# A transformer kernel with loops written out, values placed by ScalarE, and reordered passes

## The chip, the cores and the metric

The kernel runs on one core of a Trainium2 chip. The metric is the device time of one execution in microseconds (us). A core has TensorE (PE, with its weight loads as PEld), VectorE (DVE), ScalarE (ACT), GpSimd (POOL) and SyncE (SP). Each runs its own instruction stream; the streams meet only at semaphores, which the code increments with `then_inc` and waits for with `wait_ge`. All times are us unless marked ns.

## The reference

Two layers work on `x` of 64 x 64 x 128; every sum is a residual. What matters, with the weights' setup left out:

```python
# L0 cross attention: self attention, cross attention and ReLU FFN, three layer norms (stage A)
x = x + _L0_xattn_ref(_layernorm(x), ctx, ...)
# L0 ffn: 16-head causal attention, then mixture of experts (stages B and E)
hn = layernorm(x); q, k, v = split(hn @ in_proj_w.T + in_proj_b)          # head size 8
attn = softmax(where(causal, q k^T / sqrt(8), -inf)) v
x1 = x + attn @ out_proj_w.T + out_proj_b
hn2 = layernorm(x1); rp = softmax(hn2 @ router_w.T)                       # 8 experts
topw, topi = top_k(rp, 2); gates = sum(one_hot(topi) * topw)
y = sum_e gates_e * (gelu(hn2 @ w1[e]) @ w2[e])                           # 128 -> 256 -> 128
# L1 cross attention, 16 heads, queries from x, keys and values from ctx (stage C)
x = x + (softmax(q k^T / sqrt(8) + mask * -1e9) v) @ wo + bo
# L1 ffn: bitlinear 128 -> 512, gelu, bitlinear 512 -> 128 (stage C)
#   bitlinear: ternary weights, rows rounded to 8 bits by their absolute maximum
```

## The kernel before

All rows lie in SBUF as 32 tiles of 128 rows. They are worked in `NG` = 8 groups of 4 tiles (`GT` = 4; a group is 512 rows, that is 8 sequences of 64, two to a tile, one in each half of the 128 partitions). There are four stages, in order of time in the profile: A (L0 cross attention, 0 to about 260), B (heads and routing, to 580), E (experts, 587 to 751) and C (L1, to the end). The order on each engine is written by hand, engine by engine; there is no scheduler.

**B and C** are pipelines over groups: `b_pass(f)` and `c_pass(f)` exist on each engine. In pass f the heads of group f are worked, what follows the heads is done for group f - 1, and norm, queries, keys, values and the first two score units are made for group f + 1. A group has four score units k = 0 to 3 (16 heads in blocks). For a unit TensorE makes scores in PSUM, VectorE takes the row maximum and subtracts it (`dve_shift`, L851 and L853), TensorE transposes the result (`pe_probs_T`, L1317), ScalarE takes the exponential (`act_exp`, L631), TensorE multiplies by the values (`pe_attend`), and VectorE divides (`dve_attended`). Then the results are turned (`pe_turn`, L1345) and projected (`pe_out`). Keys are copied with a mask for heads (`act_keys`, L622). In B, passes 2 to 5 are a loop (`Fori`) and passes 0, 1, 6, 7 and 8 are written out; in C, passes 1 to 6 are a loop.

Values need a layout in which a tile's two sequences stand in separate columns. Before, ScalarE writes the transposed rows twice, each sequence's 64 columns two times over (`kv_twice`, L697 in B, L764 in C); TensorE multiplies 8 blocks of it by the value weights, in two halves of 4; and VectorE multiplies each half by `value_mask` (`dve_values`, L843), which blanks what belongs to the other sequence.

**Routing** in B: VectorE takes the softmax, the two best experts and their gates (`b_route`), TensorE ranks the rows (`b_rank`), VectorE makes a row's slot (`b_place`, L1004 to L1008), POOL scatters rows with their gate into the slots (`b_send`, indirect DMAs), from `xg`, which ScalarE fills (`doubled`).

**E**: rows sorted by expert stand in `PAIRS` = 36 pairs of tiles. `x_step(k)` is one step of a pipeline: on TensorE `x_down(k - 3)`, `x_tokens(k)` (transposes, L1582), `x_hidden_T(k - 2)` (L1599), `x_up(k - 1)`. Each tile has an expert number in the table `expert_i`; TensorE's sequencer loads it into a register, checks its range, and addresses the weights `e_w1` and `e_w2` by it. `experts(first, count)` loads the numbers of `count` pairs in one instruction (L1574): 14 registers ahead of steps 0 to 7, 12 at the head of each of the 7 loop rounds of 4 steps, and 6 ahead of the last three steps.

**C's start**: POOL gathers each row's two expert outputs and adds them (`y_added` issues four gathers of L575, `y_there` waits for them, `x2_ready` sets the mark `seen`, L584). VectorE's statistics of a group (L825) wait for that mark. POOL also takes the powers for the norms (`pool_rstd`, L399) and adds biases.

Of the kernel before, what the change touches and what calls it, by code (L numbers as in the profile page):

```python
# [21 lines left out]
P = 128  # L22
# [45 lines left out]
def build(nc, io, out):  # L68
    with ExitStack() as ctx:
# [99 lines left out]
        kv_twice = carve([P, G // SEQ, 2, SEQ])  # L169
# [28 lines left out]
        xg = carve([P, 2, GT, ROW])  # L198
        chosen = sb("chosen", [P, 2, GT, NE])
# [61 lines left out]
        HEADS = "twice q k q_out km v vs s sub p_T ex pv at a_T a_out o"  # L261
        H = sems("h", HEADS)
        B = sems("b", "first_in others_in v2 rs2 hn yb h_T src x1 res n_T h2 lg ex chain stored")
        R = sems("r", "picks step ranked index doubled sent totalled counted laid spread row_index moved yp_in yp_T yp")
# [35 lines left out]
        def _(sp):  # L300
# [23 lines left out]
            with sp.Fori(0, rounds - 1) as i:  # L324
                sp.wait_ge(A["ctx_T"], (i + 1) * NS)
                context_in(i + 1)
                x1_out(i)
# [9 lines left out]
            with sp.Fori(0, NG) as i:  # L337
# [19 lines left out]
            with sp.Fori(0, PAIRS // 2) as i:  # L357
# [9 lines left out]
            with sp.Fori(0, NG - 2) as i:  # L367
# [39 lines left out]
        def _(gp):  # L407
# [45 lines left out]
            with gp.Fori(0, NG // NS - 1) as i:  # L453
                for s in range(NS):
                    pool_rstd(gp, L0, (i + 1) * NS + s, small_first((i + 1) * NS + s))
            with gp.Fori(0, NG // NS) as i:
# [45 lines left out]
            def b_send(n, k):  # L502

                gp.wait_ge(R["doubled"], n + 1)
                gp.wait_ge(R["index"], n + 1)
                gp.tensor_tensor(out=slot_seen[:, k, :], in0=slots_now[:, k, :], in1=slots_now[:, k, :], op=ALU.add)
                for t in range(GT):
                    gp.indirect_dma_start(out=xs_dram, out_offset=bass.IndirectOffsetOnAxis(ap=slot_i[:, k, t:t + 1], axis=0),  # L508
                                          in_=xg[:, k, t, :].bitcast(I32), in_offset=None).then_inc(R["sent"], 16)

            def b_pass(f, at):
                if 2 <= at:
                    b_send(f - 2, 1)
                if 1 <= at <= NG:
                    pool_rstd(gp, L2, f - 1, small2)
                if 1 <= at < NG:
                    gp.wait_ge(B["x1"], f)
                    b_bias(f)
                if 1 <= at <= NG:
                    if at >= 2:  # L520
# [3 lines left out]
                if at + 2 < NG:  # L524
                    b_norm(f + 2, True)
                if 1 <= at <= NG:
                    b_send(f - 1, 0)
# [6 lines left out]
            b_pass(0, 0)  # L534
            b_pass(1, 1)
            with gp.Fori(0, NG - 4) as i:
                b_pass(i + 2, 3)
            for f in range(NG - 2, NG + 2):
                b_pass(f, f)

            gp.wait_ge(R["row_index"], 2)
            gp.wait_ge(R["sent"], NG * 2 * GT * 16)
# [11 lines left out]
            def c_pass(f):  # L554
                if f + 1 < NG:
                    pool_rstd(gp, L1, NG + f + 1, small)
                if 1 <= f:
                    pool_rstd(gp, L2, NG + f - 1, small2)
                    gp.wait_ge(C["x3"], f)
                    if f < NG:  # L560
                        c_bias(f)
                    if f >= 2:
                        gp.wait_ge(C["out"], (f - 1) * GT)
                    gp.tensor_tensor(out=x3b[:, :, :], in0=x1[:, :, :], in1=row_vec[:, 4:5, :].to_broadcast([P, GT, D]), op=ALU.add).then_inc(C["x3b"], 1)
                if f + 2 < NG:
                    y_added(f + 2, 0)
                    y_there(f + 2, 0)
                    y_added(f + 2, 1)
                    x2_ready(f + 2)
# [18 lines left out]
            gp.wait_ge(E["stored1"], PAIRS // 2 * 16)  # L588
            gp.wait_ge(C["first_in"], 16)
# [34 lines left out]
        def twice(bank):  # L624
# [1208 lines left out]
```

## Time and profile before

| | us |
|---|---|
| median of 3 runs | 1204.33 (1201.97 to 1213.52) |
| profiled execution, its own time | 1197.33 |
| its span | 1195.6 |
| busy: PE / PEld / DVE / ACT / POOL | 846.3 / 610.7 / 638.7 / 469.7 / 400.5 |

The page's head counts what each engine was busy in the span; TensorE is busy for 71% of it. PEclk is the clock that TensorE was granted, as a share of full speed. A timeline's row has start, duration, engine, line, operation, tiles, and in brackets the idle time ahead of it with the engine and line that ended it; "issue" means that nothing visible ended it. PEldq is TensorE's sequencer.

### The profile page before, as it was taken

Reading aid. Unit: us, or ns where it says so; the run is one execution under the profiler, and the core shown is the slowest. Engines: PE = TensorE matmul, PEld = TensorE weight load, DVE = VectorE, ACT = ScalarE, POOL = GpSimd, SP = SyncE. Lnnn points to the kernel's source line nnn. Section 1 sums busy time; section 2 is a strip of 40 time slices with the busy share of each in tenths; the row PEclk is TensorE's granted clock in tenths of the full one; section 3 lists DMA queues with packets and bytes.
Section 4 is the critical chain, followed back from the end, with each engine's and each line's share of the span. In section 5 each row is a group of like instructions: output and inputs, shape, how many; then the busy total and the mean of one; then the engine's idle time right before and its main releaser. Section 6 shows DMA issues by size and latency. Waiting matters only on the chain.

```text
span 1195.6 us, 17215 instructions
## 1 busy us (share of the span) xinstructions
PE 846.3 (71%) x5354; PEld 610.7 (51%) x5363; DVE 638.7 (53%) x1902; ACT 469.7 (39%) x872; POOL 400.5 (34%) x479
## 2 busy tenths in 40 slices
PE   4879687928888798882375767128877778877752
PEld 3654365416655666662265656115645555555441
DVE  5561456145665656663432333204767666767665
ACT  5655665534434554432011101023534435355232
POOL 5240124021143334333653531534425415321100
PEclk9979797967887877885588878658968778688775
DMA  9000100040000000001122211411111111010000
GB/s 296 5 1 1 35 0 0 0 106 1 9 29 16 18 20 27 28 28 36 46 70 53 68 48 45 106 22 23 14 27 18 26 26 18 22 14 17 9 1 18
DMA packets 44696, 40.23 MB, mean 34 GB/s; under 512 B 5424, under 2 KB 37232, under 8 KB 44528
## 3 DMA queue, kind: packets, MB, share of 16 engines
q1 hardware_dynamic: 31088, 26.34, 7.7%
q0 software_dynamic: 13568, 13.40, 5.8%
q8 instruction: 21, 0.34, 0.1%
q14 instruction: 19, 0.16, 0.0%
HBM read 24.35 MB, written 15.37 MB: 33 GB/s over the span
## 4 chain that ended last, share of the span: by engine, by line
PE 36%; issue 24%; DVE 21%; POOL 12%; ACT 4%; DMA 2%; DVEq 0%; POOLq 0%; another core or an unknown queue 0%; ACTq 0%; SPq 0%
PE banks L1270 29%; POOL xs_scratch L508 4%; DVE mx L851 3%; PE banks L1317 3%; DVE arena L853 2%; POOL small_a L399 2%; POOL x_all L575 2%; ACT arena L609 1%; PE banks L1599 1%; DVE arena L843 1%; POOL arena L463 1%; DVE arena L864 1%; DVE am L1182 1%; PE banks L1345 1%; DVE stats L825 1%
## 5 line engine op out<-in xcount | busy, mean ns | idle before, releaser
L1270 PE MATMUL banks<-arena 128*128 128x128 f32 (+1 forms) x2304 | 279.2, 393 | 9.7 <-DVE arena L864 6.7
L1270 PEld LDWEIGHTS banks<-arena 128*128 128x128 f32 (+1 forms) x2304 | 215.9, 196 | 66.8 <-issue 42.2
L1270 PE MATMUL banks<-arena,w_t 128*128 128x512 f32 x272 | 141.5, 637 | 7.5 <-ACT arena L666 2.5
L631 ACT ACTIVATE arena<-banks 128x512 f32<-128x512 f32 x128 | 70.3, 601 | 156.4 <-PE banks L1317 156.4
L1270 PE MATMUL banks<-e_w,arena 128*128 x432 | 91.0, 359 | 47.6 <-issue 45.2
L575 POOL DMA_INDIRECT x_all<-y_scratch,yp_i x64 | 100.1, 1564 | 61.7 <-DMA x_all<-x_scratch 32.1
L1317 PE MATMUL banks<-ident,arena 128*128 128x128 f32 x512 | 83.3, 320 | 40.8 <-DVE arena L853 40.8
L1270 PEld LDWEIGHTS banks<-e_w,arena 128*128 128x128 f32 x432 | 73.0, 228 | 62.0 <-issue 58.1
L851 DVE TENSOR_REDUCE mx<-banks 128x16 f32<-128x1024 f32 x64 | 78.1, 1220 | 39.3 <-PE banks L1270 38.2
L1270 PE MATMUL banks<-w_t,arena 128*128 128x128 f32 x512 | 81.4, 311 | 23.4 <-DVE arena L843 13.5
L1317 PEld LDWEIGHTS banks<-ident,arena 128*128 128x128 f32 x512 | 69.9, 166 | 49.2 <-DVE arena L853 46.0
L1270 PEld LDWEIGHTS banks<-w_t,arena 128*128 128x128 f32 x512 | 72.9, 217 | 42.4 <-DVE arena L843 18.5
L547 POOL DMA_INDIRECT arena<-xs_scratch,row_i x72 | 68.0, 944 | 76.1 <-DVE arena L1104 59.6
L399 POOL TENSOR_TENSOR rstd<-var_e,minus_half 128x4 f32<-128x4 f32 x16 | 16.4, 1025 | 217.3 <-DVE var_e L837 217.3
L853 DVE TENSOR_TENSOR arena<-banks,mx 128x1024 f32<-128x1024 f32 x64 | 78.3, 1224 | 2.2
L1357 PE MATMUL banks<-ident,arena 128*128 128x128 f32 x256 | 46.6, 319 | 45.5 <-ACT arena L609 30.2
L1345 PE MATMUL banks<-ident,arena 128*128 128x128 f32 x192 | 31.9, 291 | 57.7 <-ACT arena L609 44.1
L745 ACT ACTIVATE arena<-banks 128x512 f32<-128x512 f32 x34 | 20.3, 597 | 133.4 <-PE banks L1270 133.4
L1270 PEld LDWEIGHTS banks<-arena,w_t 128*128 128x128 f32 x272 | 47.6, 202 | 46.7 <-issue 23.1
L508 POOL DMA_INDIRECT xs_scratch<-arena,slot_i x64 | 62.4, 975 | 19.8 <-issue 19.8
L1357 PEld LDWEIGHTS banks<-ident,arena 128*128 128x128 f32 x256 | 35.5, 164 | 63.6 <-ACT arena L609 35.6
L1101 DVE COPY arena<-arena 128x2 f32<-128x2 f32 x36 | 8.2, 228 | 107.9 <-PE banks L1582 107.9
(229 smaller groups left out, 1343.9 us busy)
## 6 DMA issues: line engine op xcount, KB each, us to landing
y_scratch<-arena SPq DMA_DIRECT2D x36, 128.0 KB, 2.1
x_scratch<-arena SPq DMA_DIRECT2D x8, 256.0 KB, 2.3
x_scratch<-arena SPq DMA_DIRECT2D x16, 128.0 KB, 2.2
arena<-in_ctx SPq DMA_DIRECT2D x8, 256.0 KB, 2.9
out<-arena SPq DMA_DIRECT2D x8, 256.0 KB, 2.3
x_all<-x_scratch SPq DMA_DIRECT2D x2, 896.0 KB, 9.2
arena<-xs_scratch,row_i POOLq DMA_INDIRECT x72, 2.6
e_w<-in_L_ffn_w SPq DMA_DIRECT2D x1, 1024.0 KB, 8.1
```

Of the source, the lines that this page charges most:

```text
L399: gp.tensor_tensor(out=at[4], in0=at[3], in1=minus_half[:, :], op=ALU.pow).then_inc(L["rs"], 1)
L508: gp.indirect_dma_start(out=xs_dram, out_offset=bass.IndirectOffsetOnAxis(ap=slot_i[:, k, t:t + 1], axis=0), in_=xg[:, k, t, :].bitcast(I3 ...
L547: gp.indirect_dma_start(out=gx[:, n % GBUF, t, :].bitcast(I32), out_offset=None, in_=xs_dram, in_offset=bass.IndirectOffsetOnAxis(ap=row_i ...
L575: gp.indirect_dma_start(out=x_all[:, t, :], out_offset=None, in_=y_dram, in_offset=bass.IndirectOffsetOnAxis(ap=yp_i[:, k * TILES + t:k * ...
L631: act.activation(pr_T[:, k % 2, g, :, :, :], banks[:, 2 * (k % 2) + g, :].rearrange("p (r u k) -> p r u k", r=2, u=2), ACT.Exp).then_inc(H ...
L745: act.activation(hr[:, par, :, :], banks[:, 2 + par, :].rearrange("p (t f) -> p t f", t=2), ACT.Gelu).then_inc(E["hr"], 1)
L851: dve.reduce_max(of_unit(mx, k), unit_scores(k), X).then_inc(H["sub"], 1)
L853: dve.tensor_tensor(out=unit_probs(k), in0=unit_scores(k), in1=of_unit(mx, k).unsqueeze(2).to_broadcast([P, 16, SEQ]), op=ALU.subtract).th ...
L1270: return pe.matmul(dst, lhsT, rhs, start=start, stop=stop, skip_group_check=True)
L1317: last = pe.transpose(bank_tiles(2 * c + g)[:, 2 * pair + u, :], pr[:, c, g, pair, 2 * u:2 * u + 2, :].rearrange("p j k -> p (j k)"), iden ...
L1345: last = pe.transpose(bank_tiles(bank)[:, t, :], tiles[:, t, :], ident[:, :])
L1357: last = pe.transpose(bank_tiles(2 * s + bank)[:, t, :], tiles[:, t, :], ident[:, :])
```

## The change

It has five parts.

1. Every `Fori` on every engine becomes a Python `for`: all passes stand in the program, and waits are for constants.
2. Values: four matmuls from the transposed rows themselves, one increment of `h_v`, and `act_values`: four ScalarE copies of 64 partitions each that place each sequence's half into `vs`, across partition halves where needed. `kv_twice`, `twice` and `dve_values` go.
3. B's passes are written in another order on TensorE, VectorE, ScalarE and POOL. The gates are kept in `best` and copied to `xg` in `b_place`, behind waits for the sends of the group before. POOL sends both halves of a group together.
4. E: `experts` becomes `expert(n, t)`, a load of one register: one in front of `x_tokens(k)`, one behind `x_up(k - 1)`.
5. C: POOL sums group 0 alone before its mark, then group 1, then 2; `c_pass(f)` sums group f + 3. VectorE takes group 1's statistics ahead of the first shift. Passes are written in another order on all engines.

The diff, cut to its core:

```diff
+        def act_values(act, H, f, bank):
+            act.wait_ge(H["v"], f + 1)
+            for j in range(2):
+                for b in range(2):
+                    act.activation(vs[SEQ * j:SEQ * j + SEQ, :, :, VB * b + HD * j:VB * b + HD * j + HD],
+                                   bank_tiles(bank)[SEQ * b:SEQ * b + SEQ, :, :].rearrange("p t (n e) -> p t n e", e=VB)[:, :, :, HD * j:HD * j + HD], ACT.Copy).then_inc(H["vs"], 1)
...
-                act.activation(kv_twice[:, :, :, :], twice(6), ACT.Identity, bias=col("ln1b"), scale=col("ln1w")).then_inc(H["twice"], 1)
...
-            with dve.Fori(0, NG - 4) as i:
-                b_pass(i + 2, 3)
+            dve_shift(dve, H, 0, 0)
+            for f in range(NG + 1):
+                b_pass(f)
...
                 if nxt:
-                    dve_values(dve, H, f + 1, 0, 5)
-                    dve_values(dve, H, f + 1, 1, 5)
+                    dve_shift(dve, H, f + 1, 0)
                 if prev:
                     b_place(f - 1)
...
-            def experts(first, count):
-                _, of = nc.values_load_multi_w_load_instructions(expert_i[0:1, bass.ds(first * 2, count * 2)], engines=[mybir.EngineType.PE], min_val=0, max_val=NE - 1)
+            def expert(n, t):
+                return pe.value_load(expert_i[0:1, 2 * n + t:2 * n + t + 1], min_val=0, max_val=NE - 1)
...
+            def x_step(k):
+                if 3 <= k:
+                    x_down(k - 3, (k + 1) % 2, of.pop(k - 3))
+                if k < PAIRS:
+                    of[k] = [expert(k, 0)]
+                    x_tokens(k, k % 2, k % GBUF, (k // GBUF + 1) * 32)
+                if 2 <= k < PAIRS + 2:
+                    x_hidden_T(k - 2, k % 2)
+                if 1 <= k < PAIRS + 1:
+                    x_up(k - 1, (k + 1) % 2, of[k - 1])
+                if k < PAIRS:
+                    of[k].append(expert(k, 1))
...
             gp.wait_ge(C["first_in"], 16)
-            y_added(0, 0)
+            y_sum(0)
             gp.wait_ge(C["others_in"], 16)
-            y_added(1, 0)
-            y_there(0, 0)
-            y_added(0, 1)
-            y_there(1, 0)
-            y_added(1, 1)
-            x2_ready(0)
             pool_rstd(gp, L1, NG, small)
             c_bias(0)
-            x2_ready(1)
+            y_sum(1)
+            pool_rstd(gp, L1, NG + 1, small)
+            y_sum(2)
```

The order at three places follows. In it ISA and REGISTER_ALU stand for register work and checks of the sequencer.

TensorE in E, before: the end of a loop round (the last two up matmuls of `x_up`), the loop's branch, the load of 12 registers and their checks, and the next step's first down matmul.

```order
L1270 ISA [waits e_hr,e_hx]
L1270 MATMUL banks<-e_w1,arena 128x256
L1270 ISA
L1270 MATMUL banks<-e_w1,arena 128x256
L1630 REGISTER_ALU
L1630 COMPARE_AND_BRANCH
L1574 TENSOR_LOAD expert_i
L1574 ISA x12
L1270 ISA [waits e_y,e_hrT]
L1270 MATMUL banks<-e_w2,arena 128x128
```

After: the same place between two steps, from behind the up matmuls over the four down matmuls to the second load; the token transposes follow.

```order
L1553 TENSOR_LOAD expert_i
L1553 ISA x2
L1257 REGISTER_ALU [waits e_y,e_hrT]
L1257 MATMUL banks<-e_w2,arena 128x128
L1257 ISA
L1257 MATMUL banks<-e_w2,arena 128x128
L1257 REGISTER_ALU
L1257 MATMUL banks<-e_w2,arena 128x128
L1257 ISA
L1257 MATMUL banks<-e_w2,arena 128x128
L1553 TENSOR_LOAD expert_i
L1553 ISA x2
```

The load of a round has become one load behind the up matmuls and another between the down matmuls and the token transposes of every step (L1553).

TensorE at the end of a pass of B, before: keys (`h_twice` counts the doubled rows), half of the values, the turn, unit 0's scores, the other half of the values. Unit 1's scores and the ranks follow.

```order
L1270 MATMUL banks<-arena,w_t 128x512 [waits h_twice]
L1538 ISA
L1270 MATMUL banks<-w_t,arena 128x128 [waits h_twice,h_at]
L1270 MATMUL banks<-w_t,arena 128x128 x3
L1345 MATMUL banks<-ident,arena 128x128 [waits h_at]
L1345 MATMUL banks<-ident,arena 128x128 x3
L1270 MATMUL banks<-causal,fold 128x512 [waits h_km,h_q_out]
L1270 MATMUL banks<-causal,fold 128x512
L1270 MATMUL banks<-arena 64x256 x8
L1487 ISA
L1270 MATMUL banks<-w_t,arena 128x128 [waits h_twice,h_vs]
L1270 MATMUL banks<-w_t,arena 128x128 x3
```

After, first the place of the queries and keys, between the attends of units 2 and 3:

```order
L1257 MATMUL banks<-arena 128x128 [waits h_ex]
L1257 MATMUL banks<-arena 128x128
L1257 MATMUL banks<-arena,w_t 128x512 [waits b_src,b_chain]
L1257 MATMUL banks<-arena,w_t 128x512
L1257 MATMUL banks<-arena 128x128 [waits h_ex,h_vs,h_at]
```

and then, behind unit 3's attend: unit 0's scores, the values, unit 1's scores, the turn, the first row of the ranks.

```order
L1257 MATMUL banks<-causal,fold 128x512 [waits h_km,h_q_out]
L1257 MATMUL banks<-causal,fold 128x512
L1257 MATMUL banks<-arena 64x256 x8
L1257 MATMUL banks<-w_t,arena 128x128 [waits h_at]
L1257 MATMUL banks<-w_t,arena 128x128 x3
L1257 MATMUL banks<-causal,fold 128x512 x2
L1257 MATMUL banks<-arena 64x256 x8
L1331 MATMUL banks<-ident,arena 128x128 [waits h_at]
L1331 MATMUL banks<-ident,arena 128x128 x3
L1257 MATMUL banks<-picks,earlier 128x32 [waits r_picks,h_q_out]
```

Keys moved ahead of the last attend, unit 0's scores ahead of the values, and the turn behind the scores.

VectorE at the end of a pass of B, before: four value masks (L843), then the slots; two more copies, the branch and the next pass's first shift (L851) follow.

```order
L843 TENSOR_TENSOR arena<-banks,value_mask 128x2x8x16 [waits h_v]
L843 TENSOR_TENSOR arena<-banks,value_mask 128x2x8x16
L841 REGISTER_ALU
L843 TENSOR_TENSOR arena<-banks,value_mask 128x2x8x16 [waits h_v]
L843 TENSOR_TENSOR arena<-banks,value_mask 128x2x8x16
L1004 TENSOR_TENSOR place<-banks,region 128x32 [waits r_ranked]
L874 REGISTER_ALU
L1005 TENSOR_TENSOR placed<-chosen,place 128x64 [waits r_step]
L874 REGISTER_ALU
L1006 TENSOR_REDUCE slots_now<-placed 128x8 [waits r_step]
L874 REGISTER_ALU
L1007 CAST slot_i<-slots_now 128x8 [waits r_step]
```

After: the last attended unit, the first shift of the next group (L843 in this program), the slots with the copy of the gates from `best` (L1000, in the row's name the arena), then unit 1's shift.

```order
L852 RECIPROCAL rc<-banks 128x16 [waits h_pv,r_step]
L856 TENSOR_TENSOR arena<-banks,rc 64x128 [waits h_at]
L856 TENSOR_TENSOR arena<-banks,rc 64x128
L843 TENSOR_REDUCE mx<-banks 128x16 [waits h_s]
L845 TENSOR_TENSOR arena<-banks,mx 128x1024 [waits h_sub]
L994 TENSOR_TENSOR place<-banks,region 128x32 [waits r_ranked]
L995 TENSOR_TENSOR placed<-chosen,place 128x64 [waits r_step]
L996 TENSOR_REDUCE slots_now<-placed 128x8 [waits r_step]
L1000 COPY arena<-best 128x8 [waits r_step]
L1001 CAST slot_i<-slots_now 128x8
L1002 COPY slots<-slots_now 128x2x4
L843 TENSOR_REDUCE mx<-banks 128x16 [waits h_s]
```

The value masks are gone, the first shift stands ahead of the slots, and unit 3's division behind the routing.

## Rows read from the trace of the kernel before

**Rows 1.** The head of the page: span and instructions.
```profile
span 1195.6 us, 17215 instructions
```

**Rows 2.** Windows of B, E and C: length, each engine's busy us, granted clock.
```profile
414.00:485.00 71.00, 59.63 (x440) 44.45 (x440) 46.02 (x143) 32.40 (x62) 29.15 (x40) 0.81 0.08 23
...
587.00:751.00 164.00, 114.13 (x642) 97.99 (x642) 56.76 (x144) 21.49 (x36) 64.68 (x69) 0.81 0.22 56
...
980.00:1027.00 47.00, 36.79 (x254) 25.55 (x255) 31.83 (x81) 21.11 (x36) 17.71 (x15) 0.79 0.13 22
```

**Rows 3.** Timeline of TensorE's weight loads in E (start, us).
```profile
642.59 0.97 PEld L1270 LDWEIGHTS banks<-e_w,arena 128*128 128x128 f32 x8 [0.48 <-issue]
...
643.47 0.25 PEld L1582 LDWEIGHTS banks<-ident,arena 128*128 128x128 f32 x2
...
645.32 0.97 PEld L1270 LDWEIGHTS banks<-e_w,arena 128*128 128x128 f32 x8 [0.45 <-issue]
...
653.90 1.78 PEld L1270 LDWEIGHTS banks<-e_w,arena 128*128 128x128 f32 x8 [6.30 <-issue]
```

**Rows 4.** Line L1574 on TensorE's sequencer: durations ns, then starts.
```profile
L1574 PEldq TENSOR_LOAD <-expert_i x9: 1508/3081/3123, 576.5 to 740.9; - x9
...
L1574 PEldq FUSED_REGOPS  x14: 146/146/165, 578.1 to 581.8; - x14
...
L1574 PEldq TENSOR_LOAD <-expert_i x1: 1535/1535/1535, 576.5 to 576.5; - x1
...
L1574 PEldq TENSOR_LOAD <-expert_i x1: 1508/1508/1508, 740.9 to 740.9; - x1
```

**Rows 5.** Dispatch of a step's last waits, L1580 and L1605, in E.
```profile
L1580 PEldq EVENT_SEMAPHORE  x1: 51/51/51, 643.0 to 643.0; - x1
...
L1605 PEldq EVENT_SEMAPHORE  x1: 51/51/51, 643.7 to 643.7; - x1
```

**Rows 6.** Timeline of TensorE over one pass of B.
```profile
449.42 1.15 PE L1270 MATMUL banks<-w_t,arena 128*128 128x128 f32 x8 [0.88 <-DVE slots_now L1006]
...
452.48 1.97 PE L1317 MATMUL banks<-ident,arena 128*128 128x128 f32 x8 [1.91 <-DVE arena L853]
...
478.84 0.39 PE L1270 MATMUL banks<-causal,fold 64*128 64x512 bf16 x2 [1.24 <-ACT arena L622]
...
480.87 1.16 PE L1270 MATMUL banks<-w_t,arena 128*128 128x128 f32 x8 [0.61 <-DVE arena L843]
```

**Rows 7.** Timeline of VectorE in B: first shifts of passes.
```profile
413.40 1.23 DVE L851 TENSOR_REDUCE mx<-banks 128x16 f32<-128x1024 f32 x1 [0.34 <-issue]
...
484.68 1.23 DVE L851 TENSOR_REDUCE mx<-banks 128x16 f32<-128x1024 f32 x1
...
520.48 1.22 DVE L851 TENSOR_REDUCE mx<-banks 128x16 f32<-128x1024 f32 x1
```

**Rows 8.** ScalarE by line in B, 414 to 485.
```profile
L697 ACT ACTIVATE arena<-banks,cols 128x1024 f32<-128x1024 f32 x2 | 2.4, 1224 | 0.0
...
L635 ACT ACTIVATE arena<-banks 128x512 f32<-128x512 f32 x2 | 1.2, 604 | 0.0
```

**Rows 9.** Timeline of POOL, end of E and start of C.
```profile
756.82 1.60 POOL L575 DMA_INDIRECT x_all<-y_scratch,yp_i  x1 [32.12 <-DMA x_all<-x_scratch]
...
821.42 1.61 POOL L575 DMA_INDIRECT x_all<-y_scratch,yp_i  x1 [0.15 <-issue]
...
840.47 0.10 POOL L584 MEMSET seen<- 128x1 f32 x1 [1.90 <-DMA x_all<-y_scratch,yp_i]
```

**Rows 10.** Timeline of VectorE, start of C.
```profile
786.24 0.87 DVE L825 BATCH_NORM_STATS2 stats<-x_all 128x6 f32<-128x128 f32 x4 [26.61 <-POOL seen L584]
...
812.19 1.23 DVE L851 TENSOR_REDUCE mx<-banks 128x16 f32<-128x1024 f32 x1 [2.67 <-PE banks L1270]
```

**Rows 11.** Timeline of VectorE in C: the last sum of two passes.
```profile
978.50 1.12 DVE L1232 SCALAR_TENSOR_TENSOR arena<-banks,am,arena 128x128 f32<-128x128 f32 x4 [4.45 <-PE banks L1270]
...
1026.13 1.13 DVE L1232 SCALAR_TENSOR_TENSOR arena<-banks,am,arena 128x128 f32<-128x128 f32 x4 [4.46 <-PE banks L1270]
```

More of the change, by code:

```diff
@@ L323, in _ @@
                 sp.dma_start(dst, src).then_inc(W["c_in"], 16)
-            with sp.Fori(0, rounds - 1) as i:
+            for i in range(0, rounds - 1):
                 sp.wait_ge(A["ctx_T"], (i + 1) * NS)
@@ L336, in _ @@
             x2_view = x2_dram.rearrange("(s r j) d -> r s j d", s=SEQ, r=2)
-            with sp.Fori(0, NG) as i:
+            for i in range(0, NG):
                 sp.wait_ge(B["res"], i + 1)
@@ L356, in _ @@
             y_tiles = y_dram.rearrange("(t p) d -> p t d", p=P)
-            with sp.Fori(0, PAIRS // 2) as i:
+            for i in range(0, PAIRS // 2):
                 for par in range(2):
@@ L366, in _ @@
             c_context_in(1)
-            with sp.Fori(0, NG - 2) as i:
+            for i in range(0, NG - 2):
                 sp.wait_ge(C["ctx_T"], i + 2)
@@ L452, in _ @@
                 pool_rstd(gp, L0, s, small_first(s))
[L453 removed]
+            for i in range(0, NG // NS - 1):
                 for s in range(NS):
                     pool_rstd(gp, L0, (i + 1) * NS + s, small_first((i + 1) * NS + s))
[L456 removed]
+            for i in range(0, NG // NS):
                 def rstd_of(place):
@@ L638, in _ @@
         def _(act):
-            with act.Fori(0, NG // NS) as i:
+            for i in range(0, NG // NS):
                 def apply(place, tile, out):
@@ L734, in _ @@
             act_keys(act, H, 0, 0, 6)
-            b_pass(0, 0)
-            b_pass(1, 1)
-            with act.Fori(0, NG - 4) as i:
-                b_pass(i + 2, 3)
-            for f in range(NG - 2, NG + 1):
-                b_pass(f, f)
+            act_values(act, H, 0, 5)
+            for f in range(NG + 1):
+                b_pass(f)
             def x_hidden(n, par):
@@ L749, in _ @@
                 act.activation(hr[:, n, :, :], banks[:, 2 + n, :].rearrange("p (t f) -> p t f", t=2), ACT.Gelu).then_inc(E["hr"], 1)
-            with act.Fori(0, (PAIRS - 2) // 2) as i:
+            for i in range(0, (PAIRS - 2) // 2):
                 for par in range(2):
@@ L813, in _ @@
             act_keys(act, H, NG, 1, 5)
-            c_pass(0, 0)
-            with act.Fori(0, NG - 2) as i:
-                c_pass(i + 1, 1)
-            for f in range(NG - 1, NG + 1):
-                c_pass(f, f)
+            act_values(act, H, NG, 5)
+            for f in range(NG + 1):
+                c_pass(f)
         def dve_stats(dve, L, n, tile, stats, at):
@@ L888, in _ @@
             dve.wait_ge(A["x_moved"], 16)
-            with dve.Fori(0, NG // NS - 1) as i:
+            for i in range(0, NG // NS - 1):
                 for s in range(NS):
                     first_stats((i + 1) * NS + s)
-            with dve.Fori(0, NG // NS) as i:
+            for i in range(0, NG // NS):
                 def statistics(place, tile):
@@ L1133, in _ @@
             dve.tensor_copy(yp_i[:, :], banks[:, 7, 2 * D:2 * D + 2 * TILES]).then_inc(R["yp"], 1)
-            with dve.Fori(0, (PAIRS - 8) // 4) as i:
+            for i in range(0, (PAIRS - 8) // 4):
                 for c in range(4):
@@ L1351, in _ @@
             pe.wait_ge(W["masks"], SELECTS)
-            with pe.Fori(0, NG // NS) as i:
+            for i in range(0, NG // NS):
                 def transposes(s, bank, tiles):
```

322 lines of the change are left out of this document (140 added, 182 removed).

## The prediction

> **What bounds the kernel now.** I read the page's head first (span 1195.6 [rows 1]), then the windows by stage, then in each stage the timeline of the engine that is fullest. The profiled execution took 1197.33 us, 1.7 over its span; the median of the runs, 1204.33, is 0.6% above it. The sum is made against 1197.33 and raised by 0.6% at the end.
>
> The windows [rows 2] show TensorE as the fullest engine in all three stages that the change touches: 59.63 of 71 us in stage B, 114.13 of 164 in E, 36.79 of 47 in C. VectorE has 46.02, 56.76 and 31.83. In none is TensorE full, and its granted clock is 0.81, 0.81 and 0.79, so part of its busy time is work at the lower of its two levels (1.2 and 2.4 GHz). What counts is who ends TensorE's idle times.
>
> - **E.** Weight loads of consecutive steps start 2.73 apart (642.59, 645.32), but the next step after a loop head starts at 653.90 after 6.30 idle, released by nothing but "issue" [rows 3]. That is the sequencer at L1574: a load of 12 registers of 3.08, then a check of each register. The checks of the 14 registers start at 578.1 to 581.8, so 3.7/13 = 0.285 each [rows 4]; 3.08 + 12 x 0.285 = 6.5. The eight matmul loads behind it take 1.78 where 0.97 is usual [rows 3]: half clock after the gap.
> - **B.** TensorE waits for VectorE's slots (0.88), for VectorE's first shift (1.91), for ScalarE's masked keys (1.24) and for the value masks (0.61) [rows 6].
> - **C.** VectorE starts it 26.61 late, released by POOL's mark behind the gathers [rows 10]. A pass is 1026.13 - 978.50 = 47.6 long [rows 11].
>
> **The change part by part.**
>
> *Loops written out.* In B a pass's first shift starts at 413.40, two looped passes later at 484.68, and at 520.48 behind pass 6, which was already written out [rows 7]: 71.28/2 = 35.6 for a looped pass, 35.8 for the other. Loop control is worth nothing that shows: 0 for stage A, which has no other edit (bounds -2 and +3). The Trainium skill ("Runtime: NRT & Kernel Launch", Instruction fetch mechanics) says that a branch breaks the sequential prefetch and stalls; by that the written-out pass should be the shorter, and the trace does not agree (35.8 against 35.6).
>
> *E: bulk loads become 72 loads of one register.* They stand in every step, one between the down and the token matmuls, one behind the up matmuls. The seven heads go. They and the last one cost 7 x 6.30 + 3.2 (1.51 + 6 checks, [rows 4]) = 47; 39 steps of 2.73 are 106.5; together 153.8 of the 164, and the rest (10) is half clock behind the gaps.
> What the new loads cost goes by the sequencer. In the step from 642.59 the down matmuls are dispatched at 643.0 (0.41 in), the tokens' first weights at 643.47 (0.88 in), the whole step at 643.7 (1.1 in), and the next step starts 1.85 behind the tokens [rows 3, 5]. The sequencer runs 1.6 ahead, which is the cover. With L for a load and its check, the tokens start at 0.41 + L + 0.07 if that is later than 0.88, and the sequencer alone needs 1.2 + 2L. So a step is the larger of 2.33 + L (0.41 + L + 0.07 + 1.85) and 1.2 + 2L.
> No row shows a load of one register. The rows: 6 registers 1.508, 12 registers 3.08, 14 registers 1.535 [rows 4]. By the first two a register is 0.25 and L is 0.25 + 0.285 = 0.54: step 2.87, 39 steps 112, so **-52**. By the first and the third a load is 1.5 whatever it brings (and the loop's 3.08, with an address from a register, is a case by itself): L = 1.79, step 4.78, 39 steps 186, **+22**. If each small load cost the loop's 3.08: L = 3.37, step 7.94, 310, **+146**. I take the first: both sizes of load that stand inside the running pipeline, with TensorE busy, go with their registers; the 14 stand alone ahead of it. The other two stay for the rivals and the range.
> The Trainium skill ("DMA: Bandwidth & Descriptors", Latency and other measured facts) puts the floor of a tensor_load at about 600 ns; an estimate from that page would be L = 0.89, step 3.2, 39 steps 126, or -38. It also says ("Runtime: NRT & Kernel Launch", Instruction fetch mechanics) that loading registers takes about 200 ns for each even in bulk; by that 6, 12 and 14 registers would be 1.2, 2.4 and 2.8, and the rows do not agree on the third (1.535).
>
> *B: passes reordered.* Per pass, of what TensorE waits for: 1.91 goes, since the first shift of the next group now stands at the end of the pass before; 0.88 goes, since the out projection stands behind the first probability transposes; 1.24 goes, since the keys follow the queries at once and scores stand ahead of the values; 0.61 goes with the value masks; and eight value matmuls become four, 1.16 less [rows 6]. Sum 5.8. VectorE's four mask products go too. ScalarE loses one pass over 128 x 1024 (1.22) and gets four copies of 64 x 256; by its 128 x 512 rows (0.604) each is 0.3 to 0.6, so 1.2 to 2.4: no more than it lost, up to 1.2 over [rows 8], beside 38 idle of 71 [rows 2].
> New waits: the first shift stands ahead of the slots on VectorE, so the slots are 2.4 later (two of its 1.23 [rows 7]); the index copies wait for the sends of the group before, and behind them stand shift 1 and the residual sum. POOL works 29.15 of 71 [rows 2], so the sends have room; I put +1 for all new waits, between 0 and the 1.91 of the longest wait that TensorE has in a pass now. With less idle the clock should fall less: 59.63 in 71 is 29.8 busy per pass at 0.81, 24.1 at full clock (x 0.81); I take 2 of these 5.7. So 35.6 - 5.8 + 1 - 2 = 28.8, and 7 passes of steady state give 7 x 6.8 = **-48**. Bounds: only the waits for the shift and the slots (2.8) gone, -20; the clock given back whole with no new wait, -65 at most before ScalarE and VectorE bind (46.02/2 = 23 of VectorE a pass).
>
> *C: start and passes.* Now 16 gathers run from 756.82 until VectorE's 786.24. A single group's eight, with sums, take 840.47 - 821.42 = 19.05 [rows 9], so the first group is there at 775.9: **-9.6**. The first shift (812.19 [rows 10]) follows it, some 10 earlier too: group 1's statistics now stand ahead of that shift, but its sums are there at about 775.9 + 19 = 795, with some 5 to spare. POOL then has groups 1, 2 and 3 in a row, each 19; group 1's bias and residual stand behind them on its queue: +5 in the second pass (0 to 10).
> A pass loses the value set (1.16), the mask wait (0.61) and the shift wait (1.91), by their prices in B [rows 6], and a little clock: -4 (bounds -1.2, the matmuls alone, and -6.8, B's sum). Seven passes: -28. C in sum -9.6 + 5 - 28 = **-32** (-5 to -55).
>
> **Sum.** -52 - 48 - 32 = -132: 1197.33 becomes 1065, and with 0.6% **1072**. Own range: ends partly add, 1035 to 1110.
>
> **Rivals.**
> 1. *A load of one register costs 1.5.* For it: 6 and 14 registers cost the same [rows 4]. Against: 12 cost twice that. E is +22 in place of -52, total -58: 1139, with 0.6% 1146. Chance 0.24.
> 2. *Slower: every load costs what the loop's cost.* The sequencer becomes the bound of E at 1.2 + 2L a step, and TensorE idles in each. At 3.08 E is +146, total +66: 1263, or 1270. It decides where 39 x (1.2 + 2L) passes 164 + 80, at L = 2.53, a load of 2.25. Against it: both loads with constant addresses take 1.5, and the new ones have constant addresses. Chance 0.05.
> 3. *The new order only moves the waits.* TensorE goes from waiting for the shift to waiting for ScalarE's exponentials, slots or gathers, and B and C keep their passes; only E and C's start pay: -52 - 10, so 1135, or 1142. For it: VectorE has 46.02 of 71 in a serial chain. Against: the waits that I count are each for work that can be done earlier. Chance 0.07.
>
> The forecast has 0.64. The range 1035 to 1160 holds it and rivals 1 and 3, and leaves out the slower one and the tails. A change of 1% is about what a measurement of this kernel can tell. Faster by over 1%: 0.64 + 0.24 + 0.07 less the tails of these, 0.91; slower, 0.06; within 1%, 0.03.
>
> **What the profile after would show.** E: 72 single loads of about 0.25, PEld groups 2.9 apart with no gap of 6, the stage some 112 long; if the loads read 1.5 it is rival 1, and steps are 4.8 apart. B: first shifts about 29 apart, no wait for shift 0 or the value masks on TensorE, granted clock above 0.81. C: first shift 10 earlier than B's and E's gains make it; passes of 43 to 44. The forecast is wrong above all if a load is over 1.5, or if TensorE's clock stays at 0.8 in the reordered passes.

## The result, and the profile after

The changed kernel takes 1068.96 us (1065.92 to 1070.34, four runs); the kernel before, run beside it, 1207.13. The ratio is 0.885, with a 95% interval of 0.880 to 0.890. The profiled execution took 1070.32 with a span of 1068.5, 127.1 less than the 1195.6 of before [rows 1]; the forecast of 1072 lies 0.3% above the median. The terms have to be checked one by one, because a right sum can be made of wrong parts.

For that I cut both spans at the same events: the start of the second row maximum (unit 1) of the first and the last group in B and in C, the first and last load of expert weights, and POOL's first gather.

| stretch (us) | before | after | change | forecast |
|---|---|---|---|---|
| A, to B's first mark | 278.5 | 279.0 | +0.5 | 0 |
| B, seven passes | 244.3 | 194.4 | -49.9 | -48 |
| B's end, to the first expert weights | 66.5 | 68.0 | +1.5 | 0 |
| E, first to last expert weights | 162.2 | 110.6 | -51.6 | -52 |
| to the first gather | 5.3 | 5.6 | +0.3 | 0 |
| C's start, gather to C's first mark | 58.8 | 46.0 | -12.8 | -9.6 |
| C, seven passes | 307.0 | 293.0 | -14.0 | -23 |
| last pass | 72.9 | 71.9 | -1.0 | 0 |

The windows of the changed kernel (length, busy us of each engine, granted clock), for all of B, E, one pass of C and C's seven passes, answer to [rows 2]:

```profile
279.00:473.00 194.00, 174.96 (x1470) 137.59 (x1471) 150.92 (x426) 113.94 (x236) 78.31 (x100) 0.90 0.08 23
535.00:650.00 115.00, 103.39 (x639) 81.82 (x640) 54.66 (x142) 21.51 (x36) 67.95 (x72) 0.95 0.34 81
866.00:909.00 43.00, 32.78 (x251) 22.70 (x250) 31.94 (x79) 22.05 (x40) 17.64 (x15) 0.86 0.15 25
...
703.60:996.60 293.00, 230.69 (x1695) 160.27 (x1696) 202.53 (x484) 143.61 (x259) 104.97 (x90) 0.83 0.13 22
```

The clock rose in B and E (0.81 in both before), most in E, where the gaps of 6.3 were, and in a middle pass of C (0.79 before). Over C's seven passes it is 0.83, as before.

TensorE's weight loads in E, to set beside [rows 3]: no gap of 6, the token weights (L1560) 1.17 behind the down weights where it was 0.88, and 2.96 from step to step where it was 2.73.

```profile
595.56 0.97 PEld L1257 LDWEIGHTS banks<-e_w,arena 128*128 128x128 f32 x8 [0.45 <-issue]
596.73 0.20 PEld L1560 LDWEIGHTS banks<-ident,arena 128*128 128x128 f32 x2 [0.20 <-issue]
...
598.52 0.97 PEld L1257 LDWEIGHTS banks<-e_w,arena 128*128 128x128 f32 x8 [0.45 <-issue]
```

The loads themselves, on the sequencer (durations in ns, smallest, median, largest), beside [rows 4]: a load of one register takes 0.300.

```profile
L1553 PEldq TENSOR_LOAD <-expert_i x72: 296/300/557, 527.9 to 645.1; - x72
```

TensorE's waits in a pass of B, beside [rows 6]: the four of before are gone or smaller, and new ones stand in other places. The out projection and the shift's first transposes no longer wait; what waits is the second shift's transposes (0.91), the scores for the masked keys (1.18, 1.24 before) and the values for VectorE's last division (1.09; 1.08 to 1.41 in five of the passes).

```profile
390.95 1.10 PE L1303 MATMUL banks<-ident,arena 128*128 128x128 f32 x8 [0.91 <-DVE arena L845]
...
408.44 0.39 PE L1257 MATMUL banks<-causal,fold 64*128 64x512 bf16 x2 [1.18 <-ACT arena L619]
...
410.94 1.16 PE L1257 MATMUL banks<-w_t,arena 128*128 128x128 f32 x8 [1.09 <-DVE arena L856]
```

VectorE at the start of C, beside [rows 10]: the first statistics come 18.8 behind the first gather at 657.59 (29.4 before), but then VectorE waits 21.07 for the second group's mark, and the first shift follows that, at 701.18.

```profile
676.40 0.87 DVE L825 BATCH_NORM_STATS2 stats<-x_all 128x6 f32<-128x128 f32 x4 [16.18 <-POOL seen L579]
...
699.37 0.87 DVE L825 BATCH_NORM_STATS2 stats<-x_all 128x6 f32<-128x128 f32 x4 [21.07 <-POOL seen L579]
```

The last sums of two passes in the middle of C are 42.8 apart (47.6 in [rows 11]).

### The profile page after: what moved, and what is told of

It reads as the page before. It is cut to its first block, busy times and chain, and to the rows that moved or that the text cites. A ratio compares the mean times of both kernels' runs of the same rounds, so it can differ in the third digit from the quotient of the medians.

```text
span 1068.5 us, 14871 instructions
## 1 busy us (share of the span) xinstructions
PE 789.1 (74%) x5234; PEld 565.8 (53%) x5234; DVE 629.8 (59%) x1846; ACT 478.2 (45%) x926; POOL 398.7 (37%) x463
## 4 chain that ended last, share of the span: by engine, by line
PE 51%; DVE 29%; ACT 6%; POOL 5%; issue 4%; DMA 3%; SPq 1%; DVEq 0%; ACTq 0%; POOLq 0%
PE banks L1257 40%; PE banks L1303 4%; DVE arena L845 3%; DVE mx L843 3%; DVE arena L856 2%; DVE arena L1157 2%; ACT arena L606 2%; PE banks L1331 2%; POOL x_all L570 2%; PE banks L1343 2%; DVE am L1170 2%; PE banks L1577 1%; DVE arena L1172 1%; POOL xs_scratch L508 1%; PE banks L1560 1%
## 5 line engine op out<-in xcount | busy, mean ns | idle before, releaser
L1257 PE MATMUL banks<-arena 128*128 128x128 f32 (+1 forms) x2304 | 255.7, 360 | 23.5 <-DVE arena L856 19.5
L1257 PEld LDWEIGHTS banks<-arena 128*128 128x128 f32 (+1 forms) x2304 | 199.6, 180 | 75.5 <-issue 35.6
L632 ACT ACTIVATE arena<-banks 128x512 f32<-128x512 f32 x128 | 69.7, 600 | 71.8 <-PE banks L1303 71.6
L843 DVE TENSOR_REDUCE mx<-banks 128x16 f32<-128x1024 f32 x64 | 78.1, 1220 | 22.9 <-PE banks L1257 22.3
L1257 PE MATMUL banks<-e_w,arena 128*128 x432 | 78.9, 319 | 3.8 <-DVE arena L1098 0.9
L545 POOL DMA_INDIRECT arena<-xs_scratch,row_i x72 | 68.2, 947 | 35.3 <-DVE arena L1092 19.2
L1303 PEld LDWEIGHTS banks<-ident,arena 128*128 128x128 f32 x512 | 67.4, 161 | 17.1 <-DVE arena L845 17.1
L1331 PE MATMUL banks<-ident,arena 128*128 128x128 f32 x192 | 37.8, 331 | 50.8 <-ACT arena L606 32.6
L1257 PEld LDWEIGHTS banks<-e_w,arena 128*128 128x128 f32 x432 | 60.5, 193 | 18.6 <-issue 16.3
L1257 PE MATMUL banks<-w_t,arena 128*128 128x128 f32 x384 | 62.8, 319 | 9.7 <-DVE arena L856 6.0
L1257 PEld LDWEIGHTS banks<-w_t,arena 128*128 128x128 f32 x384 | 57.7, 228 | 21.4 <-DVE arena L856 8.7
L1343 PEld LDWEIGHTS banks<-ident,arena 128*128 128x128 f32 x256 | 35.1, 164 | 62.3 <-issue 21.9
L918 DVE SCALAR_TENSOR_TENSOR arena<-banks,cols,arena 128x512 f32<-128x512 f32 x24 | 18.0, 749 | 79.1 <-PE banks L1257 79.1
L399 POOL TENSOR_TENSOR small_a<-small_a,minus_half 128x4 f32<-128x4 f32 x24 | 25.7, 1070 | 104.2 <-DVE small_a L837 104.2
L1331 PEld LDWEIGHTS banks<-ident,arena 128*128 128x128 f32 x192 | 26.8, 171 | 59.7 <-issue 41.5
```

Source lines behind the costliest of these rows:

```text
L399: gp.tensor_tensor(out=at[4], in0=at[3], in1=minus_half[:, :], op=ALU.pow).then_inc(L["rs"], 1)
L545: gp.indirect_dma_start(out=gx[:, n % GBUF, t, :].bitcast(I32), out_offset=None, in_=xs_dram, in_offset=bass.IndirectOffsetOnAxis(ap=row_i ...
L632: act.activation(pr_T[:, k % 2, g, :, :, :], banks[:, 2 * (k % 2) + g, :].rearrange("p (r u k) -> p r u k", r=2, u=2), ACT.Exp).then_inc(H ...
L843: dve.reduce_max(of_unit(mx, k), unit_scores(k), X).then_inc(H["sub"], 1)
L1257: return pe.matmul(dst, lhsT, rhs, start=start, stop=stop, skip_group_check=True)
L1303: last = pe.transpose(bank_tiles(2 * c + g)[:, 2 * pair + u, :], pr[:, c, g, pair, 2 * u:2 * u + 2, :].rearrange("p j k -> p (j k)"), iden ...
```

## The experiments

Eleven kernels. The ratio given is to the kernel before, beside which each ran; the changed kernel's own is 0.885 (0.880 to 0.890). Stretches are those of the table. Seven kernels, the changed one among them, have the same code in B. Their B stretches are 190.4, 190.4 and 190.5 at a granted clock of 0.93, and 194.4, 195.4, 195.7 and 197.0 at 0.90, 0.89, 0.89 and 0.87. Behind the first two passes, a pass of this code takes 26.7 to 27.0 where its own clock is 0.98 or more, and 28.4 to 29.6 where it is 0.85 to 0.90. So a difference in B counts only outside of 190 to 197, or at the same clock. Five kernels, the changed one among them, have its code in C: the seven passes take 289.6 to 293.0, the first 31.0 to 31.9, the second 42.7 to 45.1.

### E: what the loads cost

**The kernel before, loops written out.**

```diff
-            with pe.Fori(0, (PAIRS - 8) // 4) as i:
+            for i in range(0, (PAIRS - 8) // 4):
...
```

The same for every loop of every engine.

> The kernel before with every loop written out and nothing else changed; the experts' numbers still come 12 registers at a time, now from constant addresses. My theory (loop control is worth nothing, a load costs 0.25 for each register): 1207 within 4, the loads of 12 still read about 3.08 and the gaps in E stay 6.3. Rival (a load from a constant address costs 1.5 whatever it brings, and 3.08 was the price of an address from a register): the loads read 1.5, seven gaps shrink by 1.5 each, the time falls by 11 or more. Second rival (branches break the prefetch and cost in every pass): passes of B shorter than 35.6 by over 1 and the time lower by 15 or more.

1197.57, ratio 0.991 (0.989 to 0.994). The loads:

```profile
L1574 PEldq TENSOR_LOAD <-expert_i x9: 1537/3344/3486, 576.6 to 736.2; - x9
```

Those of 12 registers take 3.0 to 3.5 from constant addresses too, so the address in a register was not what they cost: the rival of 1.5 for every load is out. But the time fell by 0.9%, against my "nothing". B is 240.1 (-4.2) and E 155.9 (-6.3); between them 3.7 come back (70.2 for 66.5). In E a round of four steps is 18.2 and 17.9 where it was 19.2 and 18.3 (starts 616.46, 635.61, 653.90 before):

```profile
615.69 1.78 PEld L1270 LDWEIGHTS banks<-e_w,arena 128*128 128x128 f32 x8 [7.61 <-issue]
...
633.92 1.78 PEld L1270 LDWEIGHTS banks<-e_w,arena 128*128 128x128 f32 x8 [6.00 <-issue]
...
651.85 1.78 PEld L1270 LDWEIGHTS banks<-e_w,arena 128*128 128x128 f32 x8 [6.00 <-issue]
```

The gaps at the heads are 0.2 to 0.4 shorter and the rest of a round a little. Passes of B are not shorter by 1 each (34.2 to 37.8 in the steady ones), so the second rival, a price in every pass, isn't borne out.

**The kernel before, with E's loads of one register alone.** TensorE's steps in E are written out with them; all other loops stay.

```diff
+                    of[k] = [expert(k, 0)]
                     x_tokens(k, k % 2, k % GBUF, (k // GBUF + 1) * 32)
...
+                    of[k].append(expert(k, 1))
```

> The kernel before with E's loads alone changed: TensorE's steps written out, one register loaded ahead of the token transposes and one behind the up matmuls; all other loops stay. My theory: single loads of 0.30, steps of 2.9 to 3.0, E about 48 shorter, so 1159 within 5. Rival (part of E's gain in the changed kernel came from the stage before it, or from the other engines' written-out loops): less than 40 gained here.

1153.27, ratio 0.954 (0.952 to 0.956). E is 110.4, as in the changed kernel (110.6), and all other stretches are those of before within 4. E's gain is its own, 51.8 here, with TensorE's written-out loop in it.

**The changed kernel with the loads of 14, 12 and 6 put back.**

```diff
-                    of[k] = [expert(k, 0)]
...
+            for i in range(0, (PAIRS - 8) // 4):
+                of = experts(i * 4 + 5, 6)
```

> The changed kernel with the loads of 14, 12 and 6 registers put back, written out. My theory: the gaps of 6.3 come back with the half clock behind them, E 45 to 50 longer, 1117. If the constant address makes a load of 12 cost 1.5: gaps of 4.8, E about 35 longer, 1104.

1115.17, ratio 0.923 (0.920 to 0.927). E is 155.9, to the tenth what it is with the loops alone written out. So of E's 51.6 the small loads give 45.3 and the written-out loop 6.3.

**The changed kernel with both loads behind the up matmuls.**

```diff
-                    of[k] = [expert(k, 0)]
                     x_tokens(k, k % 2, k % GBUF, (k // GBUF + 1) * 32)
...
-                    of[k].append(expert(k, 1))
+                    of[k] = [expert(k, 0), expert(k, 1)]
```

> The changed kernel with both of a step's loads behind its up matmuls, none between the down and the token matmuls. My theory (the sequencer runs 1.6 ahead, so the load in front of the tokens is not covered and the one behind the up matmuls is): steps go from 2.97 back to 2.73, 39 steps save 8 to 10, 1060. Rival (TensorE's own work or the gathers set the 2.97): no change within 2. Second rival (two loads in a row outrun the cover): steps of 3.2 or more, 1078 or more.

1056.98, ratio 0.873 (0.870 to 0.876), clear of the changed kernel's interval: the fastest of all. E is 103.7, 6.9 less. Steps now start 2.73 or 2.85 to 2.9 apart:

```profile
591.20 0.97 PEld L1257 LDWEIGHTS banks<-e_w,arena 128*128 128x128 f32 x8 [0.45 <-issue]
...
594.04 0.97 PEld L1257 LDWEIGHTS banks<-e_w,arena 128*128 128x128 f32 x8 [0.56 <-issue]
...
596.77 0.97 PEld L1257 LDWEIGHTS banks<-e_w,arena 128*128 128x128 f32 x8 [0.45 <-issue]
```

The place of a load decides: behind the up matmuls most of it is covered (every other step is 0.1 to 0.2 over the 2.73 of before), in front of the tokens it is not. The other 4 of the 12 lie in B, whose 190.4, at the clock of 0.93, is at the low end of what the same code gives.

### B: the order, step by step

**Keys put back behind the last attend.**

```diff
                     b_queries(f + 1)
-                    b_keys(f + 1)
                 if now:
                     pe.wait_ge(H["at"], f * 12 + 6)
                     pe_attend(pe, H, f, 3, 5)
                 if nxt:
+                    b_keys(f + 1)
```

> The changed kernel with B's keys put back behind the attend of unit 3, so that the scores of the next group follow their keys at once. My theory (a wait of 1.24 for ScalarE's masked keys was removed by that move, and the clock goes with the idle time): the wait for the masked keys in front of the scores grows from 1.2 to 2.5 to 3.2, a pass is 1.2 to 2 longer, 7 passes 9 to 14 in all: 1080. Rival (VectorE's chain sets the pass): the wait moves and the pass keeps its 27.8, within 2 of 1069.

1080.55, ratio 0.895 (0.887 to 0.903). By the total alone that isn't clear of the changed kernel; by the stretch it is: B 204.0, 7 above the highest with the changed code. The wait for the masked keys is 2.97 in place of 1.18:

```profile
391.52 0.39 PE L1257 MATMUL banks<-causal,fold 64*128 64x512 bf16 x2 [2.97 <-ACT arena L619]
```

So the early keys shorten this wait by 1.8, but they did not remove the wait of before; 1.18 of it stayed. A pass does not lose all of the 1.8: the wait of the values for VectorE's last division (1.09) is gone here. At a clock of 1.00 two passes take 27.4, 0.6 over the 26.7 of the changed code; against the kernels at 0.87 to 0.89 (B is 0.88 here) the stretch is 7 to 9 longer, about 1 a pass.

**The first shift put behind the slots.**

```diff
+                if prev:
+                    b_place(f - 1)
                 if nxt:
                     dve_shift(dve, H, f + 1, 0)
-                if prev:
-                    b_place(f - 1)
```

> The changed kernel with the next group's first shift put behind the slots on VectorE, all else as it is. My theory (the 1.91 wait for the first shift was removed by having it ahead): the slots wait for the ranks, which stand at TensorE's end of the pass, so the shift starts 5 to 6 later, TensorE waits 2 to 5 for it ahead of the probability transposes, a pass is 2 to 4 longer and the granted clock in B falls from 0.93 towards 0.85: 1085 to 1100. Rival (the wait only moves): within 3 of 1069.

1081.77, ratio 0.895 (0.890 to 0.900). B is 211.4 at a clock of 0.86, 14 above the highest, which ran at 0.87, and the wait of before is back, nearly twice as long (1.91 in [rows 6]):

```profile
396.87 1.97 PE L1303 MATMUL banks<-ident,arena 128*128 128x128 f32 x8 [3.54 <-DVE arena L845]
```

**The value matmuls run twice.**

```diff
+            for again in range(2):
-            for t in range(GT):
+                for t in range(GT):
```

> The changed kernel with each group's four value matmuls run twice into the same place, in B and in C. My theory (the value set that was dropped stood on the path, 1.16 a pass): B's passes 0.8 to 1.2 longer, the same in C, 10 to 18 in all, so 1079 to 1087. Rival (the second set is hidden, since TensorE waits for ScalarE and VectorE around it): within 4 of 1069, and the term of 1.16 a pass was not paid by the matmuls that went.

1071.05, ratio 0.885 (0.881 to 0.889): no difference from the changed kernel in the total, and that is the rival's number. The stages say something else. B is 198.8 at a granted clock of 0.93, so it has to be set beside the kernels with that clock, first the one with both loads behind the up matmuls, then this one:

```profile
279.00:469.00 190.00, 169.73 (x1474) 133.82 (x1471) 150.54 (x424) 113.57 (x235) 78.23 (x100) 0.93 0.08 24
...
278.00:476.00 198.00, 175.87 (x1529) 139.50 (x1528) 150.08 (x425) 113.42 (x236) 78.14 (x100) 0.93 0.08 23
```

TensorE is busy 6.1 longer and the stretch is 8.4 longer (3.9 of it in the first pass, at a clock of 0.77 for 0.84). Behind the first two, passes at a clock of 0.98 or more take 27.6 in place of 26.7. So in B a set of value matmuls stands on the path, with 0.9 a pass at that clock. In C it does not: the passes take 291.3, inside the 289.6 to 293.0 of the same code without the second set, and TensorE's idle time is the shorter there (58.9 in the seven passes, 62 to 65 without). My 10 to 18 for both stages fails by its half in C. That the extra work raised the clock is not shown, since three kernels without it have 0.93 too.

### C: gathers and the first passes

**16 gathers first, as before.**

```diff
-            y_sum(0)
+            y_added(0, 0)
             gp.wait_ge(C["others_in"], 16)
+            y_added(1, 0)
+            y_there(0, 0)
+            y_added(0, 1)
+            y_there(1, 0)
+            y_added(1, 1)
+            x2_ready(0)
...
```

> The changed kernel with C's start as before: 16 gathers of two groups ahead of the first mark. My theory: first statistics 29.4 behind the first gather in place of 18.8, the first shift about 10 later in C, and 2 to 5 given back in the first two passes since the second group is there sooner: 1075 to 1078. Rival (the first shift is held by the second group's sums anyway): within 3 of 1069.

1072.15, ratio 0.887 (0.879 to 0.894): 3 more, inside the interval. C's start is 55.0, 9.0 longer, as forecast. But the passes take 285.9, where kernels with the changed C take 289.6 to 293.0. The first pass is 26.2 for 31.0, and not because TensorE waits less in it. The first pass, of the changed kernel and then here:

```profile
703.60:734.60 31.00, 29.00 (x197) 19.23 (x198) 14.78 (x33) 12.09 (x23) 19.31 (x15) 0.79 0.25 35
...
712.30:738.50 26.20, 24.05 (x197) 16.92 (x198) 14.78 (x32) 11.96 (x23) 7.60 (x7) 0.96 0.14 24
```

The same 197 matmuls are busy 29.00 at a clock of 0.79 and 24.05 at 0.96, with 2.0 and 2.2 idle. With the early mark the pass begins while the clock is still at its lower level (0.50 from 704 to 711; of the 47 before, TensorE was busy 16.8); here that time, 0.50 from 705 to 712, lies ahead of the pass. Of the 9 that the early mark gains at the start, 4 to 7 come back, most of it as clock in the first pass.

**The first shift ahead of the second group's statistics.**

```diff
+            dve_shift(dve, H, NG, 0)
             dve.wait_ge(L1["ap"], (NG + 1) * GT)
             c_stats(1)
-            dve_shift(dve, H, NG, 0)
```

> The changed kernel with C's first shift ahead of the second group's statistics on VectorE. My theory (in the changed kernel those statistics wait 21 for POOL's second mark and the scores of unit 0 are ready 2.6 before it, so the 5 to spare that I had put there do not exist): the first shift starts 2 to 3 earlier and 1066 comes of it. Rival: the first pass is held elsewhere (half clock, gathers) and nothing is gained.

1067.67, ratio 0.884 (0.879 to 0.889). C's start is 1.5 shorter (44.5), the first pass 3.0 longer (34.0), the second 42.7, inside the spread: the rival. VectorE now waits inside the first pass, for the third group's mark; in the changed kernel this row, at 722.03, has no wait:

```profile
718.53 0.87 DVE L825 BATCH_NORM_STATS2 stats<-x_all 128x6 f32<-128x128 f32 x4 [6.40 <-POOL seen L579]
```

POOL gathers one group after another, 22 to 23 each (marks at 676.27, 699.17 and 720.89 in the changed kernel), and in this order that chain ends the wait in the first pass.

**The third group's gathers deferred, on top of both loads behind the up matmuls.**

```diff
+                if f == 1:
+                    y_sum(f + 2)
                 if f + 2 < NG:
                     pool_rstd(gp, L1, NG + f + 2, small)
-                if f + 3 < NG:
+                if 1 <= f and f + 3 < NG:
                     y_sum(f + 3)
```

> The changed kernel with both expert loads behind the up matmuls (as measured at 1057) and with POOL's gathers of C's group 3 moved from its first pass behind the second pass's norm power and bias. My theory (in the changed kernel the power for the second norm waits until 744.9 for these gathers while its statistics are there at 739.6): the second pass of C is 3 to 5 shorter, 1053. Rival (that pass is set by VectorE's chain): within 2 of 1057.

1065.94, ratio 0.881 (0.877 to 0.886), so slower than without the deferral. The second norm's power did come early, but the second pass is 52.6 (45.1 in the changed kernel, 43.8 without the deferral): VectorE now waits for that group's mark, with the second norm's work queued behind. The first pass is 1.9 shorter (29.5 for 31.3).

```profile
748.31 0.88 DVE L827 BATCH_NORM_STATS2 stats<-x_all 128x6 f32<-128x128 f32 x4 [9.11 <-POOL seen L581]
```

My theory on POOL's queue falls: group 3's gathers are needed by the middle of the second pass, and waiting behind them was the lesser price.

**All three edits together.** The diffs are those above.

> The same with C's first shift also ahead of the second group's statistics. That edit alone took nothing off, since the first pass of C gave back what its start gained (34.0 against 31.0); if the gathers of group 3 were what the first pass then waited for, the two together bring 2 to 3 more than the one: 1050. If it was the second group's own chain, nothing: 1053.

1068.14, ratio 0.883 (0.879 to 0.886). The first pass is 31.0 (29.5 with the deferral alone), the second again 52.6. The first pass is not shortened by the two together; the rest of the difference to the kernel above lies in B and C at other clocks (0.824 for 0.847 over the whole span) and says nothing on the edits.

## Why the prediction was right, and where its steps missed

The three sums were near in B and E and 4 off in C. The terms were not: in B and C several waits that were to go moved instead, and in B the clock made up for them, which was luck.

*E, -52.* Right in size and in its main cause. A register costs 0.30 alone and 0.25 to 0.29 among 6 or 12, so the rows from inside the pipeline were the ones to go by, and the rival that read 6 and 14 as one price is out. The model of the sequencer held in its form: the load in front of the tokens delays them, the other is mostly covered, and moving the first behind the second takes 6.9 away, where I expected 8 to 10. A load with its check took 0.69 there (the tokens' weights start 1.17 behind the down weights, which is the 0.41 + L + 0.07 of the model), not 0.54. With it 2.33 + L is 3.02, and the step is 2.96, not 2.87. (The 47 for the heads counts the 0.45 idle of any step in each gap once more, some 3; the total, 164 - 112, does not hang on it.) On the Trainium skill's floor of 600 ns ("DMA: Bandwidth & Descriptors", Latency and other measured facts) the trace does not agree for these loads: 72 of them have a median of 300 ns. The 14 registers in 1.54, behind a semaphore with TensorE idle, stay unexplained; they read the same with the loops written out (1.537).

*Loops, 0.* Missed. "Loop control is worth nothing that shows" rested on one pair of passes in B, 35.6 and 35.8, where passes of that code spread from 34.3 to 37.4; it was too little to set the cost of a branch aside. Written out, the loops are worth 0.9% (10 us), of which 6.3 lies in E, where a round's head has the branch in front of the load; both kernels with the bulk loads written out read 155.9. That B's 4.2 is the loops' is not shown: a spread of 7 comes with the same code. So E's -52 was 45 of loads and 6 of loop, where I had put all of it on the loads. That the loads' shortfall and the missing loop term cancelled was luck.

*B, -48.* The sum was right (-49.9), its terms were not. From the windows of the seven passes (before: 208.29 busy of 244, clock 0.81):

```profile
278.00:522.00 244.00, 208.29 (x1530) 155.32 (x1530) 152.85 (x451) 110.10 (x210) 82.23 (x115) 0.81 0.06 18
```

Idle fell from 35.7 to 19.0, so 16.7, where I had forecast 7 x (4.6 - 1) = 26; busy time fell by 33.3, where I had 8 of work and 14 of clock. A value set is worth 0.9 a pass at full clock by the kernel that runs it twice, 6 to 8 in all, so the 1.16 a pass was sound; the other 25 or so goes with the clock. The 9 missing in idle and the 11 too many in clock cancelled. Over the seven passes TensorE's waits for VectorE's shifts fell from 18.4 to 4.6 and those for the slots from 5.1 to 0, near what was struck out. Two did not go: the masked keys' stayed (8.7 and 8.3), and in place of the value masks' (3.1) the values wait for VectorE's last division (6.0). Two mechanisms are shown by undoing them: the shift ahead is worth some 14, 2 a pass, and the early keys 0.6 to 1 a pass, not the 1.24 of the wait that they were to remove. What the later out projection and VectorE's dropped mask products give by themselves was not run.

*C, -32.* Measured -27.8 (-12.8 - 14.0 - 1.0). The start gained more than the 9.6, which is 10.3 by its own rows (786.24 less 775.9); the first statistics came 10.6 earlier. "With some 5 to spare" missed: from the first group's mark to the second's is 22.9 where I had 19, and VectorE is released by the second at 699.17 and has no spare at all.

The seven passes of before, to set beside the last row of the windows after:

```profile
815.60:1122.70 307.10, 240.97 (x1746) 168.63 (x1752) 210.59 (x522) 139.77 (x238) 106.61 (x92) 0.83 0.12 21
```

Idle fell by 3.8 in seven passes (66.1 to 62.3), where the forecast struck out 2.5 a pass. In the last five of them the waits for the shift and the masks did go (15.8 and 7.2 before, 3.0 and 0 after), but those for VectorE's rounded hidden rows (14.5, now 22.3) and for its last divisions (3.9, now 13.2) grew instead. So taking B's prices over to C was the step that failed: there TensorE waits for VectorE all the same. The four passes in the middle are 43.3 for 47.1, -3.8 each, as good as the -4, but not by these waits: a middle pass has 10.2 idle before and after (36.79 of 47.00 in [rows 2], 32.78 of 43.00), and what fell is busy time, at a clock of 0.79 and then 0.86. The value matmuls alone are not the reason either, as a second set costs nothing in C. VectorE's mask products went too (its busy time is 8.1 less in seven passes); that they are the reason is not shown.

And the +5 stood in the wrong pass. The second, 43.6 before, is 45.1, and 42.7 to 43.8 in the other four kernels with this code, about the +1 that -4 and +5 make. The first is 31.0 to 31.9 for 29.5, where -4 was due, with less idle than before: it lost to the clock (0.79 for 0.98), not to POOL's queue. Undone, the early mark is worth 9 at the start and 2 to 6 in the end.

*The rivals.* Loads of 1.5 or 3.08 did not come. That the order only moves the waits was wrong for B in the main, and near the truth for C's steady passes, which became shorter all the same.

What stays open: why the load of 14 is so cheap; why the same code in B runs at 0.87 in one kernel and at 0.93 in another (190 to 197); why C's middle passes have a higher clock at the same idle time; and the 1.5 more between B and E.

## What to carry to other kernels

Look at an instruction of the sequencer as at any other: its price counts only where the sequencer has no lead, so put a register load where the queue ahead of it is longest (here behind the last matmuls of a step) and split a bulk load that stands at a loop's head. When work is brought forward, find who is released last after it: here VectorE waited for the next group's gathers on POOL's one queue, and the early first pass ran at a lower clock. Check terms, not sums: undo each step alone, and compare its stage at the same granted clock, since the clock can hide a cost (the second value set) or look like one.

## What the hardware showed that I had not expected

- Inside the running pipeline a register load's duration goes with the number of registers (0.30 for 1, 1.5 to 1.7 for 6, 3.0 to 3.5 for 12), whether the address is constant or not, and 14 ahead of any work took 1.54.
- The granted clock of the same B code differed between kernels (0.87 to 0.93 over the stage), and its length with it (197.0 to 190.4): as much as some single edits here.
